# Two GNN layers on 64 graphs: exponential's table asked for earlier, W1W1' in two halves, the order of loads and of every engine's work changed

**Trace summary.** The page is one execution under the profiler, slowest core; times in us unless marked ns, Lnnn a source line. Parts: engine busy times, 40 slices in busy tenths (PEclk is TensorE's granted clock), DMA queues, the critical chain, the costliest instruction groups (busy, mean ns, idle before and its releaser), DMA issues.

```text
span 76.5 us, 1534 instructions; the slowest of 8 cores (75.5 to 76.5 us)
## 1 busy us (share of the span) xinstructions
PE 69.8 (91%) x474; PEld 64.0 (84%) x474; DVE 49.9 (65%) x155; ACT 46.1 (60%) x92; POOL 20.8 (27%) x39
## 2 busy tenths in 40 slices
PE   1999989999999999999999999998799999999900
PEld 1788768889998999899999999997799898878800
DVE  4832458999959999979287556013851339869870
ACT  3313424999958999844799960599243236093610
POOL 3074728995185900034100080000000250000000
PEclk9999999999999999999999999999999999999998
DMA  0969999950000000000000000000000000000304
GB/s 9 192 148 300 223 341 297 319 197 17 0 0 0 0 4 0 0 9 0 0 0 0 0 0 13 0 0 0 0 4 0 0 9 0 0 0 20 117 0 137
DMA packets 2744, 4.50 MB, mean 59 GB/s; under 512 B 432, under 2 KB 1712, under 8 KB 2736
## 3 DMA queue, kind: packets, MB, share of 16 engines
q1 hardware_dynamic: 2592, 4.39, 20.6%
q10 hardware_dynamic: 144, 0.01, 0.1%
HBM read 3.88 MB, written 0.52 MB: 58 GB/s over the span
## 4 chain that ended last, share of the span: by engine, by line
PE 88%; DVE 4%; issue 2%; ACT 1%; DVEq 1%
PE bank L330 14%; PE bank L333 14%; PE bank L329 14%; PE bank L404 10%; PE bank L395 9%; PE bank L341 6%; PE bank L368 3%; PE bank L374 3%; PE bank L458 3%; PE bank L450 2%; PE bank L443 2%; PE bank L380 2%; PE bank L355 1%; PE bank L419 1%; PE bank L387 1%
## 5 line engine op out<-in xcount | busy, mean ns | idle before, releaser
L329 PE MATMUL bank<-c_hi,w_hi 128*128 128x248 f32 (+3 forms) x52 | 15.3, 294 | 0.0
L330 PE MATMUL bank<-c_hi,w_lo 128*128 128x248 f32 (+3 forms) x52 | 14.8, 284 | 0.0
L333 PE MATMUL bank<-c_lo,w_hi 128*128 128x248 f32 (+3 forms) x52 | 14.7, 284 | 0.0
L329 PEld LDWEIGHTS bank<-c_hi,w_hi 128*128 128x128 f32 x52 | 9.8, 189 | 0.1
L330 PEld LDWEIGHTS bank<-c_hi,w_lo 128*128 128x128 f32 x52 | 9.8, 189 | 0.1
L333 PEld LDWEIGHTS bank<-c_lo,w_hi 128*128 128x128 f32 x52 | 9.9, 190 | 0.0
L404 PE MATMUL bank<-w_raw,v 128*128 128x128 f32 x64 | 8.6, 277 | 0.0
L395 PE MATMUL bank<-agg,w_raw 128*128 128x256 f32 x32 | 8.3, 382 | 0.0
L404 PEld LDWEIGHTS bank<-w_raw,v 128*128 128x128 f32 x64 | 8.0, 192 | 0.2
L1259 POOL TENSOR_TENSOR mix_even<-h,p 128x256 f32<-128x256 f32 x2 | 1.7, 861 | 22.6 <-ACT p L797 22.6
L341 PE MATMUL bank<-warm_x,warm_w 128*128 128x512 f32 x13 | 6.3, 618 | 1.6 <-DVE warm_w L1108 1.6
(11 more groups left out here) (125 smaller groups left out, 167.2 us busy)
## 6 DMA issues: line engine op xcount, KB each, us to landing
w_raw<-lots SPq DMA_DIRECT2D x2, 544.0 KB, 9.5
x_in<-lots SPq DMA_DIRECT2D x4, 128.0 KB, 5.4
adj_in<-lots SPq DMA_DIRECT2D x4, 128.0 KB, 5.5
w_raw<-lots SPq DMA_DIRECT2D x1, 448.0 KB, 7.7
w_raw<-lots SPq DMA_DIRECT2D x1, 384.0 KB, 10.4
w_raw<-lots SPq DMA_DIRECT2D x1, 320.0 KB, 6.5
w_raw<-lots SPq DMA_DIRECT2D x1, 258.0 KB, 4.3
w_raw<-lots SPq DMA_DIRECT2D x1, 256.0 KB, 5.2
```

The lines of the kernel that those rows point to most:

```text
L329: nc.tensor.matmul(out_ps, part(w_hi, name, block_), hi, start=first, stop=False)
L330: nc.tensor.matmul(out_ps, part(w_lo, name, block_), hi, start=False, stop=False)
L333: return nc.tensor.matmul(out_ps, part(w_hi, name, block_), lo, start=False, stop=last)
```

**Starting point.**

| What | Value |
|---|---|
| time, median of 3 runs | 78.22 us (78.19 to 78.23) |
| the profiled execution's own time | 78.3 us |
| its span, slowest core | 76.5 us (75.5 to 76.5 on the 8 cores) |
| granted TensorE clock, by core | 0.990 to 1.000 |
| PE busy | 69.8 us (91%) |
| DVE busy | 49.9 us (65%) |
| ACT busy | 46.1 us (60%) |
| POOL busy | 20.8 us (27%) |
| PE's share of the chain that ended last | 88% |

**Task.**

```python
# x, adj: (64, 128, 128); W1: (128, 512); W2: (512, 128)
# layer 0
h = relu(layernorm(x))
agg = epsilon * h + adj @ h
u = agg @ W1 + b1
u = silu(u * rsqrt(mean(u**2) + 1e-6) * rms_weight)
x = x + u @ W2 + b2
# layer 1
h = relu(layernorm(x)); xc = transpose(h)
c = relu(bn1(conv1d(xc, conv1_w)))                 # 1 tap
c = bn2(conv1d(c, conv2_w, pad=8))                 # 17 taps
x_conv = transpose(relu(c + xc))
s = h @ w_se.T + b_se                              # 3 seeds
A = exp(-dist(s, s)) * adj
x_nmp = A @ relu(h @ w_msg.T + b_msg)
gi = concat(x_conv, x_nmp) @ w_ih.T + b_ih; gh = h @ w_hh.T + b_hh
r = sigmoid(gi_r + gh_r); z = sigmoid(gi_z + gh_z)
n = tanh(gi_n + r * gh_n)
x = x + (1 - z) * n + z * h
```

**Patch.** W1 transposed is loaded in two halves, W1 ahead of adj1. PE makes half of W1 W1' before `aggregate(0)` and half after it. ScalarE runs a one-column Exp after `p1_scaled(0)`. The PSUM banks are dealt out anew, and the order of work on PE, ACT, DVE and POOL is changed nearly throughout; the parts that differ most are kept here.

```diff
-LOADED = ["x0", "adj0", "w1t", "x1", "adj1", "w1", ...
+LOADED = ["x0", "adj0", "w1t_a", "w1t_b", "x1", "w1", "adj1", ...
...
+            def gram_product(c):
+                return nc.tensor.matmul(bank[GRAM_BANK][:, 0:P + 1], w1t_block(c, P), w1t_block(c, P + 1), start=c == 0, stop=c == HC - 1)
+            def gram_matrix_half():
+                pe.wait_ge(raw_ready["w1t_a"], 16)
+                for c in range(HC // 2):
+                    gram_product(c)
             def gram_matrix():
-                pe.wait_ge(raw_ready["w1t"], 16)
-                for c in range(HC):
-                    last = nc.tensor.matmul(...)
+                pe.wait_ge(raw_ready["w1t_b"], 16)
+                for c in range(HC // 2, HC):
+                    last = gram_product(c)
                 last.then_inc(gram_done, 1)
...                                   # PE, the first steps
             bias_squares()
-            keep_warm(2, bank[5][:])
+            pe.wait_ge(b1_mean_sq_ready, 1)
+            keep_warm(1, bank[4][:])
+            gram_matrix_half()
+            keep_warm(1, bank[4][:])
             aggregate(0)
             gram_matrix()
-            keep_warm(1, bank[5][:])
+            keep_warm(1, bank[4][:])
             quadratic(0)
-            keep_warm(2, bank[5][:])
+            pe.wait_ge(gram_ready, 1)
+            w1(0, 0)
+            keep_warm(1, bank[4][:])
             mean_square(0)
-            w1(0, 0)
             aggregate(1)
...                                   # PE, before: second half
-            distances(0)
-            conv2_p2_tap(0, 1)
-            seeds(2)
...
-            seeds(3)
...
-            gather(0)
-            conv2_p2_tap(1, 2)
...
-            distances(1)
...
-            gather(1)
-            r_of_xc(0)
...
-            n_of_nmp(1)
-            kept_by_features(3)
-            n_of_xc(1)
-            z_of_h2(1)
...                                   # PE, after: second half
+            seeds(2)
+            seeds(3)
+            conv2_p2_tap(0, 2)
+            distances(0)
...
+            messages(2)
+            conv2_p2_tap(1, 2)
+            distances(1)
+            gather(0)
...
+            r_of_xc(0)
+            gather(1)
...
+            n_of_nmp(1)
+            z_of_h2(1)
+            n_of_xc(1)
...                                   # ACT
+            def exp_table():
+                nc.scalar.activation(table_use[:], mean_w[:], ACT.Exp)
...
             silu_of(0, 2)
             silu_of(0, 3)
+            split_high("layer1")
+            layernorm1_relu(3)
             silu_of(1, 0)
...
             conv1_full(3)
+            split_high("ih")
+            message_relu(0)
             p1_scaled(0)
-            message_relu(0)
-            split_high("ih")
+            exp_table()
             distance_operands(1)
             exponential(0)
-            message_relu(1)
-            conv2_high(0)
-            gathered_high(0)
-            exponential(1)
-            p1_scaled(1)
-            gathered_high(1)
+            exponential(1)
+            gathered_high(0)
+            conv2_high(0)
+            p1_scaled(1)
+            message_relu(1)
             tanh_r_of(0)
             conv2_high(1)
+            gathered_high(1)
+            tanh_z_of(0)
             tanh_n_of(0)
-            tanh_z_of(0)
```

More of the change, by code:

```diff
@@ L38 @@
 CONV2_MID = W_AT["conv2"] + W_COLS["conv2"] // 2
-LOADS = {"w1t": (W_AT["w1t"], W_AT["w1"]), "w1": (W_AT["w1"], W_AT["b2"]), "w2": (W_AT["b2"], W_AT["b_msg"]),
+W1T_MID = W_AT["w1t"] + HC // 2 * (P + 1)
+LOADS = {"w1t_a": (W_AT["w1t"], W1T_MID), "w1t_b": (W1T_MID, W_AT["w1"]), "w1": (W_AT["w1"], W_AT["b2"]), "w2": (W_AT["b2"], W_AT["b_msg"]),
          "layer1": (W_AT["b_msg"], W_AT["conv2"]), "conv2_a": (W_AT["conv2"], CONV2_MID), "conv2_b": (CONV2_MID, W_AT["ih"]),
@@ L43 @@
 LOADS = {lot: slice(*ends) for lot, ends in LOADS.items()}
-LOADED = ["x0", "adj0", "w1t", "x1", "adj1", "w1", "x2", "adj2", "x3", "adj3", "w2", "layer1", "conv2_a", "conv2_b", "ih"]
+LOADED = ["x0", "adj0", "w1t_a", "w1t_b", "x1", "w1", "adj1", "x2", "adj2", "x3", "adj3", "w2", "layer1", "conv2_a", "conv2_b", "ih"]
 WIDTH = {lot: LOADS[lot].stop - LOADS[lot].start if lot in LOADS else PT for lot in LOADED}
@@ L56 @@
 V_AT = {n: i for i, n in enumerate(V_NAMES)}
[L59 to L72, removed]
+FIRST_BANK = (6, 7, 1, 7)
+SECOND_BANK = (0, 3, 2, 5)
+KEPT_BANK = (6, 6)
+SEED_BANK = (3, 3)
+MSG_BANK = (4, 0)
+DIST_BANK = (2, 1)
+NMP_BANK = (3, 2)
+P1_BANK = (1, 5)
+P0_P2_BANK = (0, 7)
+R_BANK = (4, 1)
+Z_BANK = (6, 7, 1)
+HN_BANK = (1, 3)
+IN_BANK = (3, 0)
+GRAM_BANK, BIAS_BANK = 6, 6
 WARM = 8
@@ L307, in _ @@
             load_adj(0)
-            load_weights("w1t")
+            load_weights("w1t_a")
+            load_weights("w1t_b")
             load_x(1)
+            load_weights("w1")
             load_adj(1)
-            load_weights("w1")
             load_x(2)
@@ L349, in w1t_block @@
                 return w_raw[:, at:at + n]
+            def gram_product(c):
[4 more added lines that the diff above has]
+                    gram_product(c)
             def gram_matrix():
-                pe.wait_ge(raw_ready["w1t"], 16)
-                for c in range(HC):
-                    last = nc.tensor.matmul(bank[GRAM_BANK][:, 0:P + 1], w1t_block(c, P), w1t_block(c, P + 1), start=c == 0, stop=c == HC - 1)
+                pe.wait_ge(raw_ready["w1t_b"], 16)
+                for c in range(HC // 2, HC):
+                    last = gram_product(c)
                 last.then_inc(gram_done, 1)
@@ L564, in _ @@
             quadratic(1)
-            pe.wait_ge(gram_ready, 1)
             w1(1, 0)
+            w1(1, 1)
+            mean_square(1)
             w1(0, 2)
-            mean_square(1)
             aggregate(2)
             w1(0, 3)
-            w1(1, 1)
             rms_rows(1)
             quadratic(2)
-            pe.wait_ge(b1_mean_sq_ready, 1)
+            w1(2, 0)
+            w1(1, 2)
+            mean_square(2)
+            w1(1, 3)
+            w1(2, 1)
+            w2(0, 0)
+            rms_rows(2)
             aggregate(3)
-            w1(1, 2)
-            w1(1, 3)
-            w2(0, 0)
+            w2(0, 1)
             quadratic(3)
-            w2(0, 1)
-            mean_square(2)
             w2(1, 0)
@@ L584, in _ @@
             w2(1, 1)
[L585 to L589, removed]
+            w1(2, 2)
+            w1(2, 3)
+            pe.wait_ge(x1_ready, 1)
+            kept_by_features(0)
             pe.wait_ge(x1_ready, 2)
             w1(3, 0)
-            w1(2, 2)
-            w1(2, 3)
+            rms_rows(3)
+            kept_by_features(1)
             w1(3, 1)
+            h2_by_features(0)
             w1(3, 2)
+            w1(3, 3)
+            w2(2, 0)
+            h2_by_features(1)
+            w2(2, 1)
             messages(0)
-            w1(3, 3)
-            h2_by_features(1)
             conv1(0)
-            w2(2, 0)
             messages(1)
-            w2(2, 1)
             conv1(1)
-            pe.wait_ge(x1_ready, 1)
-            z_of_h2(0)
-            pe.wait_ge(c1_ready, 1)
[L607 to L612, removed]
+            w2(3, 0)
+            pe.wait_ge(x1_ready, 3)
+            n_of_h2(0)
+            w2(3, 1)
+            pe.wait_ge(c1_ready, 2)
+            seeds(0)
+            pe.wait_ge(c1_ready, 1)
+            conv2_p0_tap(0, 0)
             pe.wait_ge(gh_n_ready, 1)
-            conv2_p0_tap(0, 0)
-            pe.wait_ge(x1_ready, 3)
             conv2_p1_tap(0, 0)
@@ L620, in _ @@
             conv2_p1_tap(0, 2)
+            seeds(1)
             conv2_p0_tap(0, 3)
             h2_by_features(2)
-            conv2_p1_tap(0, 3)
             conv2_p0_tap(0, 4)
             pe.wait_ge(kept_ready, 1)
-            seeds(0)
+            kept_by_features(2)
+            conv2_p0_tap(0, 5)
+            conv2_p1_tap(0, 3)
             h2_by_features(3)
-            conv2_p0_tap(0, 5)
-            seeds(1)
             conv2_p0_tap(0, 6)
-            pe.wait_ge(x1_ready, 4)
-            messages(2)
             conv2_p1_tap(0, 4)
@@ L636, in _ @@
             conv2_p1_tap(0, 5)
-            messages(3)
-            conv1(3)
+            pe.wait_ge(msg_sum_ready, 1)
+            r_of_h2(0)
             conv2_p0_tap(0, 8)
             conv2_p1_tap(0, 6)
+            kept_by_features(3)
             conv2_p2_tap(0, 0)
+            conv1(3)
+            conv2_p2_tap(0, 1)
             conv2_p1_tap(0, 7)
+            pe.wait_ge(dist_ops_ready, 1)
+            seeds(2)
+            seeds(3)
+            conv2_p2_tap(0, 2)
             pe.wait_ge(c1_ready, 3)
             distances(0)
-            conv2_p2_tap(0, 1)
-            pe.wait_ge(msg_sum_ready, 2)
-            seeds(2)
-            conv2_p2_tap(0, 2)
-            pe.wait_ge(msg_sum_ready, 1)
+            pe.wait_ge(x1_ready, 4)
             conv2_p0_tap(1, 0)
@@ L652, in _ @@
             conv2_p0_tap(1, 1)
+            conv2_p2_tap(0, 4)
+            conv2_p0_tap(1, 2)
```

(167 more changed lines are left out.)

**Effect.** Run time stayed within half a per cent, down by 0.31%.

The changed kernel takes 78.03 us against 78.25 us before, medians of 12 executions each; the ratio is 0.9969, 95% interval 0.9957 to 0.9982. By the ratio it is faster by 0.24 us, where 0.7 was forecast; that is 0.3%, small but outside the noise. The ratio leaves out executions in which cores ended late, such as two of the twelve after, so it differs a little from the ratio of the two medians. The time lies inside the stated range, but the gain is a third of the one forecast.

The account below looks back on a forecast made before the run. TensorE was taken to bound the kernel, busy for 69.8 of 76.5 us. Sum: 78.22 - 0.8 (hole) - 0.2 (start) + 0.35 (end) - 0.1 (VectorE) = 77.5 us, between 76.9 and 78.2.

Parts of the forecast that it names:

- the first steps: Start of the kernel: one filler fewer, against a delayed first aggregate and a wait for the bias term; counted as minus 0.2 us.
- new waits in the first layer: TensorE, first layer or before r_of_nmp(1): waits of a microsecond or more, ending at 78.6 us; chance of slower 0.10.
- The hole: TensorE ahead of the first gather: the whole 0.79 us goes through early Exp and reordered seeds and gather; minus 0.8 us.
- a filler fewer: TensorE's first steps: two fillers took 1.06 us, so dropping one is worth up to 0.5 us.
- the later aggregate: Start: half of W1W1' (1.10 us in all) and its two fillers ahead of the first aggregate delay it.
- the wait for the bias term: Start: TensorE waits for the bias term; no size of its own, counted within the 0.2 us gain.
- The end: Last long chain: z_of_h2(1) ahead of n_of_xc(1), three products issuing 0.12 us apart, costs plus 0.36 us.
- the 0.1 us given back: End: VectorE no longer has the first output in its way, which gives back 0.1 us or so.

**Why the prediction was right in direction and wrong in size.**

**Main cause.** The kernel before had a hole of 1.04 us on TensorE ahead of the first gather. The change closed it and kept 0.24 us of that, because the new order lost most of it again: 0.37 us at the end of TensorE's list, about 0.35 us in small waits in the first layer, and about 0.14 us outside the stretch described below, against less than 0.1 us won elsewhere. With nothing but the early one-column Exp put into the old kernel the time was 77.19 us against 78.35 on that chip (ratio 0.9866). The changed kernel, which holds that instruction too, has 0.9969. The forecast failed in two steps: it counted the first steps as a gain of 0.2 us, and it put new waits in the first layer at nothing.

**The hole: right that it goes, and near in size; wrong on what closes it.** The forecast took 0.8 us, from the 0.79 us of "issue" in the chain. "The stretch" here runs from the start of the copy of W1W1' (gram) to the start of VectorE's last `n_input`, the sum that goes into the last tanh; the cores of one execution agree on it within 0.1 us, but for single late ones. With the early Exp alone put into the old kernel it fell from 61.83 to 60.79 us, by 1.04. The 0.79 us left out 0.16 us that the row of the last tap covers and 0.08 us by which the gather itself ran longer behind the wait. The forecast gave the credit to the early Exp together with the new places of the seeds and the gather. Each is enough: the Exp alone closes the hole in the old order, and in the new order dropping the Exp changes nothing (61.43 us against 61.46; 78.1 us against 78.03), as with it the first exponential is finished 3.6 us before VectorE takes it up. The 1.04 us is measured in the old order; for the changed kernel it is known only that no wait stands ahead of the gather in its chain.

**The table load itself** takes 1.28 us in this case's traces. In the changed kernel it starts at 46.20, right behind an activation that ends at 46.18, and the next activation starts at 47.49. The Trainium skill, "ScalarE: Activation LUTs", section "What ACT_TABLE_LOAD costs", states about 1283 ns for the load and about 1380 ns for a drain, 2.66 us for a switch. The trace agrees on the load; it shows no drain, and here the measurement decides.

**The start: the step that failed first.** The forecast was a gain of 0.2 us, from a filler fewer. Fillers (matmuls whose output nobody reads) between the first steps stand where TensorE waits anyway. From gram's copy to `rms_rows(0)`, where TensorE puts the first pair's RMS factors into rows, took 3.52 us before and 3.45 us after: quadratic form, VectorE, mean square, VectorE, GpSimd, each waiting for the last. w1(0, 0), a product with W1, took a filler's place there, and a wait for GpSimd took w1(0, 0)'s place. With w1(0, 0) put back that wait vanished, TensorE waited 0.43 us for VectorE instead, and the stretch was 0.17 us longer. So the move was good, for 0.17 us. The filler was worth nothing: that run has one filler fewer than the old kernel and takes the same 3.52 us, as the old kernel's wait for VectorE was 0.22 us there. Ahead of gram's copy, making half of W1W1' before the first aggregate won nothing and most likely cost: with it made whole behind the aggregate, the ratio to the old kernel went from 0.9969 to 0.9928, 0.3 us, though on another chip; with z_of_h2(1) put back as well, the same move gave only 0.1 us, within the noise. The forecast named two things that can do it, the later aggregate and the wait for the bias term (0.25 us), and then gave them less weight than the filler. No run tells them apart.

**The end: right on the cost, wrong on the 0.1 us given back.** The move of z_of_h2(1) ahead of n_of_xc(1), the product that the last `n_input` needs, was put at plus 0.36 us, from three products 0.12 us apart. Putting it back shortened the stretch by 0.37 us. The ratio fell to 0.9891 (0.9849 to 0.9932), more than 0.37 us would make, but with a wide interval. The 0.1 us that VectorE was to give back was not there: in the kernel before, `n_input` started at 70.47, within 0.1 us of TensorE's end (70.37), as well.

**The term that the sum left out.** New waits in the first layer stood in the forecast only as the way to a slower kernel, at a microsecond or more, and as nothing in the sum. They came, at a third of that size. From `rms_rows(0)` to the last `n_input` the changed kernel needs 58.01 us with z_of_h2(1) ahead and 57.63 with it behind; the old order with the early Exp needs 57.29. The difference of 0.34 us is made up of small steps. The clearest is `mean_square(2)`, which now has only two products of W1 between `quadratic(2)` and itself and finds VectorE not done. TensorE, changed kernel, core 0, the two products of W1 and the mean square behind them, first for the second pair and then for the third:

```profile
12.95 1.03 PE L405 MATMUL bank<-agg,w_raw 128*128 128x256 f32 x4
13.82 0.55 PE L390 MATMUL bank<-mean_w,quad 128*128 128x1 f32 x4
```

```profile
16.41 1.03 PE L405 MATMUL bank<-agg,w_raw 128*128 128x256 f32 x4
17.40 0.58 PE L390 MATMUL bank<-mean_w,quad 128*128 128x1 f32 x4
```

The second pair's mean square starts 0.87 us behind the start of those products, the third's 0.99. TensorE's weight loads and VectorE at the latter:

```profile
17.37 0.52 PEld L390 LDWEIGHTS bank<-mean_w,quad 128*128 128x128 f32 x4 [0.34 <-issue]
```

```profile
16.78 0.47 DVE L1001 SCALAR_TENSOR_TENSOR quad<-bank,gram_bias,agg 128x256 f32<-128x256 f32 x1
```

VectorE's result is ready at 17.25, and the weight load that takes it up starts at 17.37. No run put this part of the order back alone. The size, 0.34 us, is the difference between two kernels that differ in the whole order, in the order of the loads and in the use of the PSUM banks, and which of these moves makes which of the waits is left open.

**The sum as it was.** In the stretch: minus 1.04 for the hole, plus 0.37 for z_of_h2(1), plus 0.35 for the first layer, minus 0.07 up to `rms_rows(0)`: minus 0.39, and 61.84 - 61.46 is 0.38. The 0.35 is what was left between two runs and no measurement of its own, so that this sum closes is no further proof. Outside the stretch 0.38 - 0.24 = 0.14 us was lost. In the profiled executions W1W1' was ready 0.2 us later on the slowest of the cores compared, but it varies by 0.9 us between cores.

**What to carry to other kernels.**

Where one engine is busy for 90% of the span, give each moved piece its own term, the small waits too: here one instruction was worth 1 us in the old order, and the changed kernel that also holds it is 0.8 us slower (ratios 0.9866 and 0.9969). Test the single cheap part alone before it is bundled, and see whether two parts of a change cure the same wait. Here a filler next to a chain of latencies was not time to be won (3.52 us with one as with two), but a later product moved into its place was worth 0.17 us. What was moved ahead of the product that the last chain hangs on cost its full length, 0.37 us.

**What the runs showed of the hardware.**

How early TensorE reaches its upper clock differs between the cores of one execution, and so does the time at which W1W1' is ready. At the lower clock fillers of 512 columns start 0.43 us apart (512 / 0.43 is 1.2 GHz), and the matmuls of 128 columns, of which the trace has two for each f32 product, start 0.21 us apart; at the upper clock, 2.4 GHz, the latter are 0.11 us apart. The same piece of the changed kernel on core 2 and core 3, timeline, TensorE:

```profile
6.75 1.06 PE L355 MATMUL bank<-w_raw 128*128 128x129 f32 x4
7.46 0.78 PE L343 MATMUL bank<-warm_x,warm_w 128*128 128x512 f32 x1
8.04 1.05 PE L378 MATMUL bank<-adj_eps,h 128*128 128x128 f32 x4
```

```profile
6.17 0.61 PE L355 MATMUL bank<-w_raw 128*128 128x129 f32 x4
6.54 0.47 PE L343 MATMUL bank<-warm_x,warm_w 128*128 128x512 f32 x1
6.85 0.60 PE L378 MATMUL bank<-adj_eps,h 128*128 128x128 f32 x4
```

The granted clock of the profile's rows is 1.00 in both stretches, so this level is read from the spacing of the matmuls. Core 2 stayed at the lower one until about 11 us, copied gram at 9.99 us instead of 7.94, and ended 2.3 us later. In the profiled executions of the four kernels that make half of W1W1' first and wait for the bias term, 4 of 32 cores copied gram at 9.7 us or later; in the four that make it whole behind the aggregate, none of 32 did, and the latest was at 8.75 us. Ahead of it TensorE stood idle for 0.25 us in the first kind, waiting for the bias term.

The core spans of every execution say the same more weakly. Leaving out three executions with cores at a granted clock below 0.94, one or two cores ended more than 1 us behind the median of the eight in 12 of 42 executions of the first kind and in 5 of 63 of the second, all 5 of them of the kernel before. So the pause isn't needed for a late core, but may make it more frequent; no trace shows what those five were. That the pause is what holds the clock down is argued from these counts and was not tried alone.
